# Four couples of fields looked up by one-hot matrices of 512 columns, and shorter leads for turning gathered couples

### What is the reference?

```
e    = stack([tbl_f[ids[:, f]] for f in range(40)])      # [2048, 40, 64]
z    = [ e_i . param[:, pair(i,j), :] . e_j  for i < j ] # 780 pairs, one number each
h    = concat([z, dense_ctx])                            # [2048, 796]
h    = relu(h @ W_top1 + b_top1)                         # 512
h    = relu(h @ W_top2 + b_top2)                         # 256
y    = h @ W_top3                                        # [2048, 1]
```

### What does the change do?

Four couples (0 to 3) are looked up instead of two. One one-hot operation now covers both fields of a couple (512 columns instead of 256), and the ring of one-hots has 16 places instead of 32 of half the size. The looked-up values of four couples lie in four PSUM banks, so half 1 waits for all four copies. Gathered couples are turned one half ahead of their first need (couples 4 to 10) or two (11 to 19), where it was one or two up to couple 10 and four after. 64 gathers are left of 72.

```diff
-LOOKED_COUPLES = [0, 2]
+LOOKED_COUPLES = [0, 1, 2, 3]
-ONEHOTS = 32
+ONEHOTS = 16
-TURN_LEAD = {4: 1, 5: 1, 6: 1, 7: 1, 8: 1, 9: 2, 10: 2}
-LEAD = 4
+EARLY_LEAD, LATE_FROM = 1, 11
+LEAD = 2
...
-    TURN_AFTER.setdefault(max(-1, FIRST_HALF[F] - 1 - TURN_LEAD.get(F, LEAD)), []).append(F)
+    TURN_AFTER.setdefault(max(-1, FIRST_HALF[F] - 1 - (EARLY_LEAD if F < LATE_FROM else LEAD)), []).append(F)
...
-        onehot = sb("onehot", [P, ONEHOTS, B])
+        onehot = sb("onehot", [P, ONEHOTS, 2 * B])
...
-            return T_slot(1 + LOOKED_COUPLES.index(F))[:, 0:B]
+            bank, slot = divmod(LOOKED_COUPLES.index(F), 2)
+            return T_slot(1 + slot)[:, UNIT * bank:UNIT * bank + B]
...
-                    act.wait_ge(onehot_used, 2 * SLICES * (LOOKED_COUPLES.index(F) + 1))
+                    act.wait_ge(onehot_used, SLICES * (LOOKED_COUPLES.index(F) + 1))
...
-                for i in range(2 * SLICES):
-                    t, x = divmod(i, 2)
-                    i += 2 * SLICES * n
+                for t in range(SLICES):
+                    i = SLICES * n + t
                     if i >= ONEHOTS:
                         dve.wait_ge(onehot_used, i - ONEHOTS + 1)
-                    dve.tensor_scalar(onehot[0:SLICE_ROWS, i % ONEHOTS, :], looked_ids[0:SLICE_ROWS, 2 * n + x, :],
+                    dve.tensor_scalar(onehot[0:SLICE_ROWS, i % ONEHOTS, :],
+                                      looked_ids[0:SLICE_ROWS, 2 * n:2 * n + 2, :].rearrange("p x n -> p (x n)"),
                                       row_of[:, t:t + 1], None, ALU.is_equal).then_inc(onehot_made, 1)
...
-                    for i in range(2 * SLICES):
-                        t, x = divmod(i, 2)
-                        i += 2 * SLICES * n
+                    for t in range(SLICES):
+                        i = SLICES * n + t
                         pe.wait_ge(onehot_made, i + 1)
-                        pe.matmul(turned_values(F)[E * x:E * (x + 1), :], looked_tables[0:SLICE_ROWS, 2 * n + x, t, :],
-                                  onehot[0:SLICE_ROWS, i % ONEHOTS, :], start=(t == 0), stop=(t == SLICES - 1)
-                                  ).then_inc(onehot_used, 1)
+                        for x in range(2):
+                            mm = pe.matmul(turned_values(F)[E * x:E * (x + 1), :],
+                                           looked_tables[0:SLICE_ROWS, 2 * n + x, t, :],
+                                           onehot[0:SLICE_ROWS, i % ONEHOTS, B * x:B * (x + 1)],
+                                           start=(t == 0), stop=(t == SLICES - 1))
+                        mm.then_inc(onehot_used, 1)
...
+                if h == 1:
+
+                    pe.wait_ge(p_ready, len(LOOKED_COUPLES))
```

More of the change, by code:

```diff
@@ L32 @@
 WARM_UP = 5
-AHEAD, PACE = 5, 160
-TURN_LEAD = {4: 1, 5: 1, 6: 1, 7: 1, 8: 1, 9: 2, 10: 2}
-LEAD = 4
+AHEAD = 5
+SPACE = 160
+EARLY_LEAD, LATE_FROM = 1, 11
+LEAD = 2
 def pair_index(i, j):
@@ L143, in build @@
         started = sb("started", [P, 1])
-        paced = sb("paced", [P, 2, PACE])
+        space = sb("space", [P, 2, SPACE])
         h1 = sb("h1", [P, M1, B])
@@ L170, in turned_values @@
                 return turn[:, :]
-            return T_slot(1 + LOOKED_COUPLES.index(F))[:, 0:B]
+            bank, slot = divmod(LOOKED_COUPLES.index(F), 2)
+            return T_slot(1 + slot)[:, UNIT * bank:UNIT * bank + B]
         ids_loaded = sem("ids_loaded")
-        paced_cleared = sem("paced_cleared")
+        space_cleared = sem("space_cleared")
         spaced = sem("spaced")
@@ L244, in _ @@
         def _(pool):
-            pool.memset(paced[:, 0, :], 0.0).then_inc(paced_cleared, 1)
-            pool.wait_ge(paced_cleared, 1)
+            pool.memset(space[:, 0, :], 0.0).then_inc(space_cleared, 1)
+            pool.wait_ge(space_cleared, 1)
             pool.wait_ge(ids_loaded, 16)
@@ L260, in _ @@
                             pool.wait_ge(spaced, k)
-                        pool.tensor_tensor(paced[:, 1, :], paced[:, 0, :], paced[:, 0, :], ALU.add
+                        pool.tensor_tensor(space[:, 1, :], space[:, 0, :], space[:, 0, :], ALU.add
                                            ).then_inc(spaced, 1)
```

### What did one profiled run look like?

The page is one execution under the profiler, slowest core; times in us unless marked ns, Lnnn a source line. Parts: engine busy times, 40 slices in busy tenths (PEclk is TensorE's granted clock), DMA queues, the critical chain, the costliest instruction groups (busy, mean ns, idle before and its releaser), DMA issues.

```text
span 214.0 us, 3871 instructions; the slowest of 8 cores (206.3 to 214.0 us)
## 1 busy us (share of the span) xinstructions
PE 188.4 (88%) x1404; PEld 114.9 (54%) x1404; DVE 130.3 (61%) x133; ACT 14.3 (7%) x34; POOL 102.8 (48%) x149
## 2 busy tenths in 40 slices
PE   7098757949799999889887999999999999999995
PEld 5084435523465564555445545555666665558583
DVE  0299552442767768756865687887878778882000
ACT  2001100000000000010000000001001000010032
POOL 0688888888888888988988700000000000000000
PEclk9769965876999999999999999999999999999999
DMA  4893322218433565747333333332233000000000
GB/s 47 204 292 75 77 67 69 70 23 240 149 98 101 159 192 142 190 147 228 74 110 74 120 98 101 100 84 88 76 101 97 3 3 0 3 0 0 3 0 0
DMA packets 12174, 19.81 MB, mean 93 GB/s; under 512 B 2679, under 2 KB 2824, under 8 KB 12156
## 3 DMA queue, kind: packets, MB, share of 16 engines
q1 hardware_dynamic: 9402, 16.80, 25.7%
q0 software_dynamic: 2304, 2.36, 6.1%
q10 hardware_dynamic: 450, 0.40, 1.6%
HBM read 19.55 MB, written 0.00 MB: 91 GB/s over the span
## 4 chain that ended last, share of the span: by engine, by line
PE 69%; POOL 18%; DMA 5%; issue 5%; DVE 1%; ACT 0%; POOLq 0%; DVEq 0%; ACTq 0%
PE T L392 39%; PE z L406 19%; POOL stage L254 12%; POOL paced L261 6%; PE T L431 6%; DMA stage<-tbl,idx 3%; DMA idx<-ids 2%; PE turn L371 2%; PE T L460 1%; DVE prod L344 1%; PE z L413 1%; PE T L466 0%; PE z L418 0%; ACT h L304 0%; POOLq L260 0%
## 5 line engine op out<-in xcount | busy, mean ns | idle before, releaser
L344 DVE TENSOR_TENSOR prod<-T,pT 128x1024 f32<-128x1024 f32 x100 | 117.3, 1220 | 54.4 <-PE T L392 48.1
L392 PE MATMUL T<-pT,w 64*128 64x256 f32 x800 | 102.9, 399 | 6.1 <-issue 4.5
L392 PEld LDWEIGHTS T<-pT,w 64*128 64x128 f32 x800 | 76.2, 192 | 39.3 <-issue 32.8
L254 POOL DMA_INDIRECT stage<-tbl,idx x72 | 69.1, 960 | 16.9 <-POOL paced L261 11.3
L406 PE MATMUL z<-prod,consts_sb 128*32 128x512 f32 x384 | 48.3, 622 | 0.0
L261 POOL TENSOR_TENSOR paced<-paced 128x160 f32<-128x160 f32 x72 | 33.2, 461 | 1.4
L406 PEld LDWEIGHTS z<-prod,consts_sb 128*32 128x32 f32 x384 | 10.3, 112 | 24.0 <-issue 24.0
L320 DVE TENSOR_SCALAR onehot<-looked_ids_sb,row_of_sb 125x256 f32<-125x256 int32 x32 | 12.7, 474 | 7.9 <-DMA row_of_sb<-row_of 7.9
L371 PE MATMUL turn<-consts_sb,stage 128*128 128x128 f32 x36 | 8.2, 313 | 10.2 <-DMA stage<-tbl,idx 10.2
L361 PE MATMUL T<-onehot,looked_tables 125*64 125x256 f32 x64 | 10.7, 455 | 5.4 <-DVE onehot L320 5.4
L277 ACT COPY pT<-turn 128x256 f32<-128x256 f32 x18 | 6.7, 372 | 121.9 <-PE turn L371 88.8
(11 more groups left out here) (17 smaller groups left out, 7.6 us busy)
## 6 DMA issues: line engine op xcount, KB each, us to landing
w<-param SPq DMA_DIRECT2D x50, 256.0 KB
w_sb<-w SPq DMA_DIRECT2D x7, 256.0 KB
stage<-tbl,idx POOLq DMA_INDIRECT x72
looked_tables<-tbl SPq DMA_DIRECT2D x4, 224.0 KB
w_sb<-w SPq DMA_DIRECT2D x1, 512.0 KB
looked_ids_sb<-looked_ids ACTq DMA_DIRECT2D x1, 256.0 KB, 6.2
looked_ids_sb<-looked_ids SPq DMA_DIRECT2D x1, 256.0 KB
consts_sb<-consts ACTq DMA_DIRECT2D x1, 111.0 KB, 7.5
```

The lines of the kernel that those rows point to most:

```text
L254: pool.indirect_dma_start(out=stage[:, n, c, x, :], out_offset=None, in_=tables[f][:, :], in_offset=bass.IndirectOffsetOnAxis(ap=idx[:, c, ...
L344: dve.tensor_tensor(prod[:, b % PROD_RING, half, :, :, :], T_slot(h).rearrange("p (t v n) -> p t v n", t=2, v=UNITS_PER_HALF), couples_of( ...
L392: mm = pe.matmul(T_slot(h)[:, UNIT * t + B * v:UNIT * t + B * (v + 1)], w[rows, b % W_RING, cols], pT[rows, couple, :], start=True, stop=True)
```

### How long did it take before?

| what | value |
|---|---|
| time, median of 3 runs | 214.4 us (213.72 to 228.05) |
| profiled execution: its own time, its span | 215.56 us, 214.0 us |
| spans of the 8 cores | 206.3 to 214.0 us (core 7 the slowest) |
| PE busy | 188.4 us (88%) |
| DVE busy | 130.3 us (61%) |
| POOL busy | 102.8 us (48%) |
| chain that ended last | PE 69%, POOL 18%, DMA 5%, issue 5% |

### What did the forecast say?

Gathering was taken to bound the kernel up to couple 8's turn, with TensorE nearly always busy after it. The sum was 214.4 - 6.1 (earlier turn) + 0.5 (weight batch 9) = 208.8 us, between 205.5 and 212.8 us.

### Faster or slower?

The edit saved 3.4% of the run time.

The kernel after the change takes 206.7 us (205.88 to 207.69 us). Its ratio to the kernel before is 0.966, with a 95% interval of 0.955 to 0.977. The forecast was 208.8 us, or 0.974.

A forecast was written before the change was run, and what follows sets the result against it.

The forecast's parts named there:

- an earlier turn of couple 8: After h12: couple 8 turned at 50.7 us instead of 56.77 us, 6.1 us earlier.
- a late weight batch: Weight batch 9, requested only after h16 and needed at h18: 0.5 us given back.
- Gathers bind before, and not after, up to couple 8: Gathering sets the pace before; with couples 1 and 3 out of the queue, later couples are issued about 12.8 us earlier.
- The start of h0: First bilinear step: starts near 31.4 us instead of 23.40 us, 8 us later, behind VectorE's one-hots.
- the wide one-hot: VectorE's one-hot of 512 columns: 0.66 us each by interpolation, 32 of them 21.1 us from 9.32 us.
- TensorE's four passes per one-hot hide beneath that: Lookups before h0: four TensorE passes per one-hot, 0.12 us each, hide beneath VectorE's making of the one-hots.
- The clock as the strongest way to slower: Lookups staying at half clock last until about 44 us, kernel takes 220 us; chance of slower 0.06.
- From h0 to the turn of couple 8: TensorE from h0 to the end of h12: steps, reductions, turns and waiting for products, 19.3 us.
- waits for products: TensorE between h0 and the end of h12: perhaps 1.8 us of waiting for products.
- After that no gather should be late: Once h0 has started near 31.4 us, no gather should be late.
- later turns of couples 9 and up move nothing: Turning couples 9 and up later moves nothing on the path.
- The tail of 157.2 us: From couple 8's turn to the span's end: TensorE nearly always busy for 157.2 us, the change removing no work from it.

### Why was the prediction right, and where it was not?

The change looks up couples 0 to 3 with one-hots of 512 columns instead of couples 0 and 2 with 256, and turns gathered couples later. I forecast 208.8 us, as 214.4 us less 6.1 us for an earlier turn of couple 8 plus 0.5 us for a late weight batch. Measured were 206.7 us, ratio 0.966 (0.955 to 0.977). **The main cause of the gain is that four gathers for each of couples 1 and 3 no longer stand before the others, so TensorE stops waiting for gathers up to couple 8.** Core 2, an ordinary one, turned couple 8 11.55 us earlier. With couples 0 and 2 alone looked up and all else of the change kept, the ordinary cores took 206.6 us, as before the change (206.8 us), against 195.8 us with it.

Point by point:

- **Gathers bind before, and not after, up to couple 8: right.** Core 2 waited 2.06 us for couple 8 and turned it at 55.96 us; with the change it turned it at 44.41 us without a wait.
- **The start of h0: right in kind, 4.6 us too late.** I said that VectorE's one-hots set it, at 31.4 us; it was 26.79 us on core 2. The mis-sized term is the wide one-hot: 0.66 us by the slope of the products, where 32 of them took 17.9 us, 0.56 us each, which is 3.2 us of the 4.6 us. Another 1.2 us is the start of the one-hots, 8.14 us on core 2, where I had put the slowest core's 9.32 us. The shortest one-hots took 340 ns with 256 columns and 474 ns with 512, so 256 more columns cost 134 ns, where the products, which read PSUM and a second tensor, need 1,216 ns for 1,024 columns. The Trainium skill, page "VectorE: DVE Perf Modes", section "The perf-mode tier table", says that an fp32 tensor_scalar between SBUF tiles runs at twice the rate that an fp32 operation with a PSUM operand or with two tensors gets; the trace agrees for these one-hots, made from int32 ids, with 1.9 columns a nanosecond. With two operations of 256 columns per one-hot instead, h0 began at 34.35 us and an ordinary core took 202.4 us, 6.6 us more: slower one-hots do move the start, and nearly all of it reaches the end.
- **"TensorE's four passes per one-hot hide beneath that": only just.** Its lookups began at 10.49 us on core 2, after a wait of 5.02 us for the table, and ended at 26.86 us without a pause, 0.8 us behind the last one-hot. On core 6 they ended 2.0 us behind it. One-hots faster still would thus bring little more unless the lookups began sooner or at the full clock.
- **The clock as the strongest way to slower: it came in part, and cost 2 us at most.** On core 2 the granted clock was 0.50 from 8 to 12 us and 0.65 from 12 to 16 us, with 28 passes in these 4 us, and 1.00 from 16 us on, with 41 passes in 4 us. I had reckoned 220 us for lookups that stay at half the clock; they did not stay, and the lookups ended at most 2.0 us behind the one-hots.
- **From h0 to the turn of couple 8: 19.3 us forecast, 17.6 us measured** (44.41 - 26.79). I had added 1.8 us for waits for products that did not come.
- **"After that no gather should be late", and "later turns of couples 9 and up move nothing": wrong for an ordinary core.** With h0 that early, couple 11 is just in time (0.80 us of waiting on core 2). Turned two halves sooner, as the leads of before have it, it made TensorE wait 3.12 us and the ordinary cores took 199.6 us instead of 195.8 us. The shorter lead is worth 3.8 us there. On the slowest core it shows nothing: 205.5 us was the time with the leads of before, in two executions.
- **0.5 us given back by weight batch 9, requested late: small, as said, on ordinary cores, and without effect on the result.** The wait for it was at most 1.23 us on them and 3.24 us on the slowest core of the profiled execution. With ten batches requested at once an ordinary core was 1.3 us faster (194.5 us), and the kernel's time the same within its interval (ratio 0.964, 0.953 to 0.975).
- **The tail of 157.2 us, carried over from the slowest core: the step that hid the rest.** That span contained the slowest core's own waits, and I took them as fixed. On ordinary cores the change was worth 11.0 us, nearly twice my 6.1 us. The slowest core's lag behind them grew from 5.3 us to 9.1 us, and so 8.1 us were left in its span. The two lags are from different chips; on one and the same chip it was 5.3 us before the change and 9.4 us with the change and ten weight batches requested at once. My number came out near by luck in part, through two errors that partly cancel: a gain too small, and a lag taken as constant.

The lag comes with GpSimd's gathering. With the gathers of couples 12 to 19 and the fillers behind them left out of the changed kernel (couples 4 to 11 turned a second time in their place), it fell to 1.4 us and the time to 198.6 us, in four executions of six, while the other cores stayed at 195.8 us. In the other two the slowest core trailed by 5.7 and 9.2 us; the one with a profile had lost it by 57.23 us, just before its last gather. In the kernel before, the same cut took the lag from 7.5 us to 2.3 us. Whether it is the gathers, their transfers or the fillers was not separated.

This also fits why the change enlarged the lag: before, TensorE waited for gathers up to couple 8 on every core, and delays of the slowest core fell into those waits (it turned couple 8 at 56.77 us, core 0 at 55.92 us). The leads of before, put back into the changed kernel, bring a wait for couple 11 back to all cores, and the lag was 4.3 us. There the trace shows the delays vanish: the slowest core had lost 2.66 us by the turn of couple 11 and waited for its gather 0.39 us, where core 2 waited 3.12 us. That the same happened before the change is inferred from this. It stays open how one core's TensorE comes to wait while its GpSimd gathers, and why it is that core. The Trainium skill, page "SBUF — State Buffer", section "Who interferes with whom", says that a VectorE instruction with at most one SBUF input, outside the two-port modes, does not contend with GpSimd. The trace agrees for the products, which read PSUM and one SBUF tile: on the slowest core after the change they took 1,214 to 1,226 ns while gathers ran and 1,214 to 1,225 ns afterwards, and what came late was their start.

### What carries over to other kernels?

Where a slow producer on a side engine binds an early stretch, taking its first items away moves all later ones, and the gain goes on until the next wait, here the one-hots and lookups in front of h0 and the gather of couple 11. Take the rate of an operation from rows of its own kind, with its own kinds of operands, and not from another operation on the same engine. If the metric is the slowest of several cores, write the sum twice, for an ordinary core and for the slowest, and ask which waits of the ordinary core hide what the slowest suffers.

### What did the runs show of the hardware?

With all gathers one core of the eight trails the others, the same one in nearly all executions on a chip (7 on one, 5 on another, 1 where the changed kernel was timed), by medians of 4.3 to 9.4 us out of some 200. Its VectorE products are as long during gathers as after them, to within 1%, and its TensorE no longer waits soon after GpSimd's last gather: the last such wait ended at 107.73 us in one profile, where the last gather was issued at 107.9 us, and at 113.42 us in another, where it was issued at 109.75 us. Leaving out 32 of 64 gathers with their fillers, which ordinary cores did not notice (195.8 us both ways), brought the kernel from 206.7 to 198.6 us, as much as the change itself had brought, and not one row of an ordinary core hints at it.
